# Three bf16 parts of the destinations' logits summed after one set of products, and the token weights turned one block later

**Profile.** The page is one execution under the profiler, slowest core; times in us unless marked ns, Lnnn a source line. Parts: engine busy times, 40 slices in busy tenths (PEclk is TensorE's granted clock), DMA queues, the critical chain, the costliest instruction groups (busy, mean ns, idle before and its releaser), DMA issues.

```text
span 808.7 us, 15213 instructions
## 1 busy us (share of the span) xinstructions
PE 700.1 (87%) x4447; PEld 594.0 (73%) x4448; DVE 518.4 (64%) x1246; ACT 185.9 (23%) x651; POOL 452.5 (56%) x511
## 2 busy tenths in 40 slices
PE   3786788788889798899999999898849989999995
PEld 2663666677778687678768887777738879999995
DVE  8713656565555565564656665656659983989896
ACT  2433111111112211111111112102223423233331
POOL 4216677777677777567757776676601350333332
PEclk9897779888888888687878888876868989999998
DMA  7257455455455544345535444453300001010000
GB/s 226 78 136 232 118 135 137 134 134 134 125 135 134 135 134 133 87 122 134 131 98 148 131 123 118 114 135 100 95 0 1 1 9 76 28 33 27 27 28 22
DMA packets 61672, 81.82 MB, mean 101 GB/s; under 512 B 30893, under 2 KB 42299, under 8 KB 61469
## 3 DMA queue, kind: packets, MB, share of 16 engines
q0 software_dynamic: 18816, 52.21, 24.0%
q1 hardware_dynamic: 41597, 27.41, 12.4%
q10 hardware_dynamic: 1184, 1.18, 0.4%
HBM read 74.11 MB, written 6.64 MB: 100 GB/s over the span
## 4 chain that ended last, share of the span: by engine, by line
PE 50%; POOL 15%; issue 14%; DVE 14%; DMA 4%; DVEq 2%; ACT 1%; ACTq 0%; POOLq 0%; SPq 0%
PE ps L489 15%; POOL G L387 14%; PE ps L600 8%; PE ps L613 8%; PE ps L465 7%; PE ps L561 3%; DMA G<-htab,srcr 3%; PE ps L424 2%; PE ps L559 2%; DVE wprod L1110 1%; DVE stats L794 1%; DVE G L1093 1%; PE ps L437 1%; DVE x L1097 1%; DVE msg L937 1%
## 5 line engine op out<-in xcount | busy, mean ns | idle before, releaser
L387 POOL DMA_INDIRECT G<-htab,srcr x392 | 373.9, 954 | 162.0 <-issue 124.6
L489 PE MATMUL ps<-msg,oh 128*128 128x260 f32 x784 | 246.3, 483 | 28.8 <-DVE oh L951 28.6
L489 PEld LDWEIGHTS ps<-msg,oh 128*128 128x128 f32 x784 | 193.0, 251 | 75.3 <-issue 33.8
L465 PE MATMUL ps<-ad,ohT 128*128 x1752 | 116.5, 201 | 13.1 <-DVE ohT L908 9.4
L937 DVE TENSOR_TENSOR msg<-G,ps 128x1024 f32<-128x1024 f32 x98 | 119.0, 1214 | 11.8 <-issue 5.7
L465 PEld LDWEIGHTS ps<-ad,ohT 128*128 128x128 bf16 x1752 | 112.3, 167 | 16.0 <-issue 15.0
L600 PEld LDWEIGHTS ps<-xnT,w 128*128 128x128 f32 x800 | 97.7, 200 | 3.8 <-issue 1.8
L600 PE MATMUL ps<-xnT,w 128*128 128x128 f32 x800 | 98.2, 283 | 2.1 <-ACT wide L775 1.6
L613 PE MATMUL ps<-w,wide 128*128 128x256 f32 x400 | 90.4, 379 | 1.3 <-DVE acc L1117 1.3
L613 PEld LDWEIGHTS ps<-w,wide 128*128 128x128 f32 x400 | 74.1, 190 | 10.6 <-issue 1.5
L404 POOL TENSOR_SCALAR G<-acc,mw 128x256 f32<-128x256 f32 x25 | 23.1, 923 | 99.4 <-DVE mw L1150 87.4
(11 more groups left out here) (150 smaller groups left out, 676.2 us busy)
## 6 DMA issues: line engine op xcount, KB each, us to landing
dstb<-dstu_d SPq DMA_DIRECT2D x49, 256.0 KB
G<-htab,srcr POOLq DMA_INDIRECT x392
htab<-hst SPq DMA_DIRECT2D x25, 130.0 KB, 2.2
out<-G SPq DMA_DIRECT2D x24, 128.0 KB, 1.7
w<-in_L_ffn_w SPq DMA_DIRECT2D x4, 512.0 KB
kT<-w_d SPq DMA_DIRECT2D x1, 1600.0 KB, 6.1
x<-in_x SPq DMA_DIRECT2D x2, 640.0 KB, 9.6
srcr<-in_src SPq DMA_DIRECT2D x48, 4.0 KB
```

The lines of the kernel that those rows point to most:

```text
L387: gp.indirect_dma_start(G[:, q % RING, k, :], None, htab, bass.IndirectOffsetOnAxis(ap=srcr[:, q, k:k + 1], axis=0)).then_inc(s_g[q % RING ...
L465: m = pe.matmul(ps[:, p, 4 * k:4 * k + 4], ohT[:, columns, k:GE:TILES], ad3[:, bass.ds(b, 1), j, :].rearrange("p a h -> p (a h)"), start=F ...
L489: m = pe.matmul(ps[:, 3, 0:ROW], oh[:, k, :], msg[:, k, :], start=(k == 0), stop=(k == TILES - 1))
```

**Old kernel.**

| what | value |
|---|---|
| three timed runs | 813.1, 815.22, 815.33 us; median 815.22 us |
| profiled execution | 810.47 us |
| its span, first to last instruction | 808.7 us |
| mean granted TensorE clock | 0.851 of full speed |
| edge loop, first gather to last | 57.8 to 583.0 us |
| token stage, first product up to last store issued | 606.8 to 803.8 us |

**Reference program.**

```python
# x (3125, 256) float32; 50000 edges src -> dst, sorted by dst; edge_weight per edge
xn = layernorm(x)
# graph attention, 4 heads of 64
h        = einsum('ni,hio->hno', xn, W)
attn_src = einsum('hno,hod->hn', h, a_src);  attn_dst = einsum('hno,hod->hn', h, a_dst)
e = attn_src[:, src] + attn_dst[:, dst]
e = where(e >= 0, e, 0.2 * e) * edge_weight
e_exp = exp(e - max(e))
denom = segment_sum(e_exp, dst)
graph = segment_sum(h[:, src] * e_exp / (denom[:, dst] + 1e-10), dst)
# linear attention on xn: 4 heads of 32, softmax of k over the nodes
mix = (softmax(k).T @ v applied to q) @ W_out + b_out
x = x + graph + mix
# feed-forward of the tokens whose weight is among the 1561 largest of 3125
xn2 = layernorm(x);  weights = xn2 @ wr + br
y = gelu(xn2 @ w1 + b1) @ w2 + b2            # 256 -> 1024 -> 256
out = xn2 + x + (y * weights for the chosen tokens, 0 for the others)
```

**Change tried.** Two places change. In the edge loop a visit multiplies `ohT` by the three parts of the block at once: 8 products with 12 columns in the place of 24 with 4, into 96 columns of PSUM in the place of 32 (`WP = 3 * HEADS`); the sum over the three parts is a new DVE instruction in `logits` (`parts_summed`), which stands ahead of the wait for the gathered rows, and the following sum then reads its result from `et`.

In the token stage the weights are turned behind `down(6)` (`WT_AT = 7`); the ranking begins a round later, at round 8, with two blocks in every round. The last two blocks (`DIRECT = 23`) take another way: POOL makes b2 x weight + residual ahead of the result of PE, and DVE then does the product with the weight and the sum in one instruction straight from PSUM (`write_output`). The list of semaphores has three more names (`parts_summed`, `output_based`, `direct_out`); that hunk is left out here.

```diff
--- before.py
+++ after.py
@@ -62,6 +62,7 @@
     PREST = EREST // TILES
     LOOPS = NG // LISTS
     WIDE = 4 * P
+    WP = 3 * HEADS
     CHUNKS = -(-N // WIDE)
     TURNS = (LOOPS - 2) // 2
     MADE_AT, MIXED_AT = LISTS - 1, LISTS - 1 + TURNS * LISTS
...
@@ -206,7 +207,8 @@
         exq = ps[:, 7, 256:256 + 4 * TILES].rearrange("p (k h) -> p k h", k=TILES)
         iotap = ps[:, 7, 384:512]
         FIRST_BATCHES = ((0, 1), (1, BODY - 1))
-        WT_AT = 6
+        WT_AT = 7
+        DIRECT = NB - 2
         DLP = 10
         TABLES_AT, LISTS_AT = 9, (19,)
 
...
@@ -334,7 +336,10 @@
                 sp.dma_start(wrow, w_d.rearrange("(a b) p -> a (b p)", a=1).to_broadcast([P, NB * P])).then_inc(S["weights_spread"], 16)
                 for t in range(NB):
                     rows = P if t < NB - 1 else REST
-                    sp.wait_ge(S["out_staged"], t + 1)
+                    if t < DIRECT:
+                        sp.wait_ge(S["out_staged"], t + 1)
+                    else:
+                        sp.wait_ge(S["direct_out"], t - DIRECT + 1)
                     sp.dma_start(out[t * P:t * P + rows, :], ob[0:rows, t % 4, :]).then_inc(s_out[t % 4], 16)
                 for k in range(4):
                     sp.wait_ge(s_out[k], 16 * len(range(k, NB, 4)))
...
@@ -396,14 +401,20 @@
                 gp.wait_ge(S["xn2_ready"], t + 1)
                 gp.tensor_tensor(x[:, t, :], x[:, t, :], acc[:, t, 0:D], ALU.add).then_inc(S["xn2_added"], 1)
             for t in range(NB):
-                gp.wait_ge(S["y_taken"], t + 1)
                 gp.wait_ge(S["xn2_added"], t + 1)
                 gp.wait_ge(S["rank_steps"], 2 * t + 2)
                 if t >= 4:
                     gp.wait_ge(s_out[t % 4], 16 * (t // 4))
-                gp.tensor_scalar(ob[:, t % 4, :], acc[:, t, 0:D], mw[:, t:t + 1], None, ALU.mult).then_inc(S["y_weighted"], 1)
-                gp.wait_ge(S["y_weighted"], t + 1)
-                gp.tensor_tensor(ob[:, t % 4, :], ob[:, t % 4, :], x[:, t, :], ALU.add).then_inc(S["out_staged"], 1)
+                if t < DIRECT:
+                    gp.wait_ge(S["y_taken"], t + 1)
+                    gp.tensor_scalar(ob[:, t % 4, :], acc[:, t, 0:D], mw[:, t:t + 1], None, ALU.mult).then_inc(S["y_weighted"], 1)
+                    gp.wait_ge(S["y_weighted"], t + 1)
+                    gp.tensor_tensor(ob[:, t % 4, :], ob[:, t % 4, :], x[:, t, :], ALU.add).then_inc(S["out_staged"], 1)
+                else:
+
+                    gp.tensor_scalar(ob[:, t % 4, :], b2b[:, :], mw[:, t:t + 1], None, ALU.mult).then_inc(S["y_weighted"], 1)
+                    gp.wait_ge(S["y_weighted"], t + 1)
+                    gp.tensor_tensor(x[:, t, :], ob[:, t % 4, :], x[:, t, :], ALU.add).then_inc(S["output_based"], 1)
 
 
         @block.tensor
...
@@ -461,15 +472,15 @@
             def add_dst(p, b, columns):
 
                 for k in range(TILES):
-                    for j in range(3):
-                        m = pe.matmul(ps[:, p, 4 * k:4 * k + 4], ohT[:, columns, k:GE:TILES], ad3[:, bass.ds(b, 1), j, :].rearrange("p a h -> p (a h)"),
-                                      start=False, stop=False, skip_group_check=True)
+
+                    m = pe.matmul(ps[:, p, WP * k:WP * (k + 1)], ohT[:, columns, k:GE:TILES], ad3[:, bass.ds(b, 1), :, :].rearrange("p a j h -> p (a j h)"),
+                                  start=False, stop=False, skip_group_check=True)
                 return m
 
             def expand(g):
 
                 first, _, last = blocks_of(pe, regs, g % LISTS)
-                pe.matmul(ps[:, g % 2, 0:4 * TILES], zrow[:, 0:P], zrow[:, 0:4 * TILES], start=True, stop=False, skip_group_check=True)
+                pe.matmul(ps[:, g % 2, 0:WP * TILES], zrow[:, 0:P], zrow[:, 0:WP * TILES], start=True, stop=False, skip_group_check=True)
                 with pe.If(first < last):
                     with pe.Fori(first, last) as b:
                         pe.reg_add(expanded, expanded, 1)
...
@@ -913,11 +924,13 @@
                 ekh = e.rearrange("p (k h) -> p k h", k=TILES)
                 if q % RING == 0:
                     dve.reg_add(rows, rows, 16 * TILES)
+                dve.wait_ge(S["attn_dst_last"], ready)
+                dve.tensor_reduce(ekh, ps[:, q % 2, 0:WP * TILES].rearrange("p (k j h) -> p k h j", k=TILES, j=3), AX.X, ALU.add).then_inc(S["parts_summed"], 1)
                 dve.wait_ge(s_g[q % RING], rows)
                 if g == NG - 1:
                     dve.wait_ge(S["padding_loaded"], 48)
-                dve.wait_ge(S["attn_dst_last"], ready)
-                dve.tensor_tensor(ekh, ps[:, q % 2, 0:4 * TILES].rearrange("p (k h) -> p k h", k=TILES), G[:, q % RING, :, HF:ROW], ALU.add).then_inc(S["logit_sum"], 1)
+                dve.wait_ge(S["parts_summed"], ready)
+                dve.tensor_tensor(ekh, ekh, G[:, q % RING, :, HF:ROW], ALU.add).then_inc(S["logit_sum"], 1)
                 dve.wait_ge(S["logit_sum"], ready)
                 dve.scalar_tensor_tensor(out=e, in0=e, scalar=NEG_SLOPE, in1=e, op0=ALU.mult, op1=ALU.max).then_inc(S["logit_leaky"], 1)
                 dve.wait_ge(S["logit_leaky"], ready)
...
@@ -1116,6 +1129,12 @@
                 dve.wait_ge(S["weight_ready"], t + 1)
                 dve.tensor_tensor(acc[:, t, 0:D], ps[:, 4 + t % 3, 0:D], b2b[:, :], ALU.add).then_inc(S["y_taken"], 1)
 
+            def write_output(t):
+
+                dve.wait_ge(S["y_ready"], t + 1)
+                dve.wait_ge(S["output_based"], t - DIRECT + 1)
+                dve.scalar_tensor_tensor(out=ob[:, t % 4, :], in0=ps[:, 4 + t % 3, 0:D], scalar=mw[:, t:t + 1], in1=x[:, t, :], op0=ALU.mult, op1=ALU.add).then_inc(S["direct_out"], 1)
+
             for k, (base, n) in enumerate(FIRST_BATCHES):
                 add_graph(base, n)
                 invert(base, n, len(NORMED) + 1 + k)
...
@@ -1151,11 +1170,14 @@
 
             ranked = 0
             for t in range(taken, NB):
-                take_output(t)
+                if t < DIRECT:
+                    take_output(t)
+                else:
+                    write_output(t)
                 if t == WT_AT + 1:
                     dve.wait_ge(S["weights_spread"], 16)
                 if t >= WT_AT + 1:
-                    for _ in range(min(1 + t % 2, NB - ranked)):
+                    for _ in range(min(2, NB - ranked)):
                         rank_tokens(ranked)
                         ranked += 1
             assert ranked == NB
```

4 lines of the change are left out of this document (2 added, 2 removed).

**Predicted.** PE, in a ring with DVE, was taken to make DVE's messages late for POOL's gathers, worth 21 us at most. Loop 15 plus token stage 4.9 off 810.47 gives 790.6, at the median 795.3 us; 8-in-10 range 788 to 809.

**After the run.** Change in run time: -2.4%.

Four timed runs of the changed kernel took 792.09, 795.05, 795.24 and 797.97 us, median 795.14 us; before it was 815.22 us. The ratio is 0.9759 with a 95% interval of 0.972 to 0.9798, so the kernel is faster by 2.0 to 2.8%. The forecast was 795.3 us. The sum was right; of what it was made of, not all was.

The account below looks back on a forecast made before the run.

Parts of the forecast that it names:

- Loop, 15 of a possible 20: Edge loop: shorter gaps on PE from round 22 on give 20 us, of which 15 are taken; ends 0 and 21.
- five double rounds: Rounds 22, 26, 30, 38, 42, two visits and two attention blocks: gap 8.03 becomes 5.98 us, 10.2 us in all.
- The clock, 5 us on the sums: Edge loop: PE idles longer ahead of the sums, so a lower clock slows them, taking 5 of the 20 us.
- First half, 0: First 192 gathers of the edge loop: POOL's own pace hides PE's saving, so 0 us gained.
- floor of 4.57 us: Edge loop: shortest time from `turn` to the next sums that DVE and ACT allow, 4.57 us, read from round 46.
- Turning: Token stage: turning the weights later removes PE's idle time and slow `up`; PE gets ahead by about 6.6 us.
- Ranks and the tail, -4.9: Token stage end: two ranks a round, then POOL's four last pairs hold the last store; the stage gains 4.9 us.
- The clock takes the gain: Rival, edge loop: sums average 5.7 us for 5.06, 16 of the 20 us go; 806 us, chance 0.17.
- POOL's pace: Rival, edge loop: all of PE's delay goes and only POOL's gathers bind; loop -21, 789 us, chance 0.13.
- The ranks: Rival, token stage: a round of two ranks takes 9.1 us and holds PE; stage gains 0.4, 800 us, chance 0.05.
- port: Rival, edge loop: the sum with two SBUF operands holds a gather each time; 9 us, 804 us, chance 0.03.
- slower: Rival, edge loop: sums at 6.55 us in every group of the second half; +12, 827 us, chance 0.07.

Follow-up runs that it names:

- e_products: The changed kernel's edge loop with the token stage of the kernel before; 798.44 us, ratio 0.9799.
- e_reduce2: The changed kernel with the new reduction done twice, the second into a tile nobody reads before it is overwritten; 795.8 us, ratio 0.977.
- e_spread: The changed kernel with one block of `mix` in each of rounds 23 to 47, none with two; 790.52 us, ratio 0.9706.
- e_one_mix: The changed kernel with the second `mix` block of rounds with two cut to its bias product, without the attention's part; 790.54 us, ratio 0.9719.

**Why the prediction was right, and where it was wrong.**

**Cost of a product.** Right. 584 products took 43.9 us (forecast near 40), 8 of them 0.66 us and 16 of them 1.13 to 1.15 us, where 24 and 48 took 1.62 and 3.06. A product of 12 columns costs no more than one of 4.

**Loop, 15 of a possible 20.** Right in size by the medians (14.8 us) and by the profile of the same loop in `e_products` (541.1 - 527.0 = 14.1 us, and as much in `e_reduce2`, with its second reduction); that of the changed kernel itself has 7.7 us. The composition was not what I had. The gaps, term by term, less than before:

| term, us | forecast | after | `e_products` |
|---|---|---|---|
| five double rounds | 10.2 | 0.4 | 6.0 |
| rounds 23 and 34 | 1.7 | -2.2 | 0.5 |
| six rounds of 5.0 to 5.1 us before (27, 29, 32, 33, 36, 37) | 3.0 | 3.0 | 2.2 |
| rounds 24, 35, 41 | 5.4 | 4.4 | 3.5 |
| the others from 22 to 47 | 0 | 0.0 | -1.7 |
| all | 20 | 5.6 | 10.5 |

The gaps were to give 20 us and slower sums to take 5 of them. The gaps gave 10.5 in the better of the two; the rest came from places that I had put at nothing or at a loss. Three terms were wrong:
- *Five double rounds, 8.03 to 5.98, 10.2 us.* This step failed. It took the 2.05 us off a row of PE's pieces, as if PE stayed packed and the other pieces kept their durations. After the change the five gaps are 6.2, 9.1, 8.3, 9.1 and 9.4 us, 0.4 us less in sum than before (42.5 us). Piece by piece, from the start of one to that of the next with idle time apart, the products of these rounds went from 15.1 to 5.3 us, 9.8 us less, as I had it. But idle time inside the gaps, ahead of the zeros and of the products (0.78 and 0.59 us in round 34), rose from 1.8 to 7.2 us, and `mix` with its bias from 20.1 to 23.1. In `e_products` the idle time is 5.6 us and `mix` with its bias 19.5, so the idle time is the larger part in both. I had also not seen that the second block of the row was at half pace already (2.08 us); with all of it at 1.00 the gap is 4.82 us. In round 34, counted at 0.7, the products gave 1.0 us, idle time took 1.4, `mix` with its bias 2.9 and the rest 0.3: it gave back 3.6 us.
- *The clock, 5 us on the sums.* This was wrong in its sign. The sums took 5.12 us on average where they had taken 5.30 (5.10 in `e_products`), over 24 groups some 4 us less, not 5 more. The average in the prediction, 5.06 us, was itself too low: it divides by 25 groups what a window held of 392 records, and these are 24.5 groups. `mix` and its bias in rounds 26, 30, 34, 38 and 42 took 5.9 us more than before in the changed kernel's execution, and 0.6 in `e_products`: a price near the 5 us, in another place and not in every execution.
- *First half, 0.* It gave 3.1 us (1.7 in `e_products`). It is at the start: PE's two `expand`s stand ahead of the products for the keys, whose next chain began at 61.55 us for 63.51 before, and the messages of group 0, behind DVE's passes over the keys, came 3.4 us sooner, counted from the first gather. POOL had waited there for the third group's buffer: from the start of one gather to that of the next it was 2.8 us, for 6.2 before. I took the first half to be POOL's pace but for 8.0 us, and didn't ask what these 8.0 us were.

The floor of 4.57 us was none either: rounds 33 and 36 took 3.88 us in the changed kernel, and round 25 had taken 3.89 before.

**POOL.** The wait for messages fell to 18.6 us where I had named 15 as the bound, and the last gather ended at 576.0 us, that is it started at 575.05, past the 572 that I had given as the point at which I am wrong. By this criterion the profiled execution says wrong; in `e_products` and `e_reduce2`, where the wait is 12.3 and 14.3 us, the last gather starts 510.4 us behind the first, which is 568 us if the first stands where it stood before, and says right. The criterion was laid on one execution of a loop that scatters by 6 us.

**Reduction and sum, 0.** Right: 0.25 us (forecast 0.3), under the wait for rows; twice of it costs nothing that could be measured. No gather was held: their mean is 956 ns with the new operands, 954 before, so the estimate of up to 9 us for a held gather did not come true. The Trainium skill, page "SBUF — State Buffer", section "SBUF: two separate sides", has the lock for a DVE instruction with two inputs in SBUF only against a GpSimd instruction that reads SBUF, a condition that the prediction left out; the trace shows no sign of the lock in this mix of instructions.

**Turning.** Right. PE is packed through it, where the earlier trace rows have 4.04 us of idle time and 6.25 us of slow `up`:

```profile
656.29 3.62 PE L624 MATMUL ps<-w,wide 128*128 128x256 f32 x16
659.75 0.27 PE L638 MATMUL ps<-ident,wtok 128*25 128x128 f32 x1
659.86 3.74 PE L611 MATMUL ps<-xnT,w 128*128 128x128 f32 x32
```

**Ranks and the tail, -4.9.** Right, link by link: 4.8 us. They answer to the earlier trace rows, outputs on DVE, then POOL, then PE's two last `down`s.

```profile
783.64 0.76 DVE L1130 TENSOR_TENSOR acc<-ps,b2b 128x256 f32<-128x256 f32 x2
...
789.51 0.48 DVE L1136 SCALAR_TENSOR_TENSOR G<-ps,mw,x 128x256 f32<-128x256 f32 x1 [5.11 <-POOL x L417]
791.22 0.48 DVE L1136 SCALAR_TENSOR_TENSOR G<-ps,mw,x 128x256 f32<-128x256 f32 x1 [1.22 <-POOL x L417]
```
```profile
784.27 0.92 POOL L410 TENSOR_SCALAR G<-acc,mw 128x256 f32<-128x256 f32 x1 [2.74 <-DVE acc L1130]
...
787.68 0.92 POOL L415 TENSOR_SCALAR G<-b2b,mw 128x256 f32<-128x256 f32 x1
...
790.39 0.72 POOL L417 TENSOR_TENSOR x<-G,x 128x256 f32<-128x256 f32 x1
```

From 784.27 on POOL does four pairs without a pause, 6.84 us (forecast 6.9), and DVE's last output waits 1.22 us for the last of them. `down(24)` waited 0.8 us for an output (forecast 1.1), and no more was lost to the ranks.

**Rivals.** *The clock takes the gain*: its place was `mix` and its bias, not the sums, and it took 5.9 us in one execution and 0.6 in another. *POOL's pace* (789 us) was reached to 1.5 us by `e_spread` and `e_one_mix`, which both change `mix`, and not by the change as it is. *The ranks*, *port*, *products dear* and *slower* fell.

**What stays open.** Why one execution is packed in round 30 and another isn't. Both run the same instructions; that an earlier difference of the clock is handed on from round to round fits, but no run isolates it. What made the sums shorter is open too. And the distance of the profiled execution to the median: before it lay 4.75 us below, after 2.8 us above. I moved the sum by a distance that doesn't carry over. That the forecast fitted to 0.2 us is luck; that it lay within 3 us is not wholly so, for the product's cost and the token stage were right; the loop's size came in part from terms that I had wrong.

**What to carry to other kernels.**

When work is taken from an engine that waits in a ring with others, its new idle time must be placed, not only counted: here 43 us less on PE in the second half made that half 4 us shorter in one execution of the loop and 12 in another. In the rounds with two long pieces most of the saving became idle time between PE's pieces (after the change) or a good third of it (`e_products`), and in some the pieces ran at half the clock. Look at the durations in a row before taking it as a model: this one had a slow piece in it. Spreading the long pieces evenly over the rounds (0.9706) brought at least as much as a filler (0.9735; the intervals touch). A term read from one execution should carry the scatter of the loop it stands in.
